# Softmax shift of a windowed attention: from a matmul into the PSUM scores to a VectorE addition on the way to SBUF

## What was changed

The transpose of the maxima, its copy and the selection matmul go. VectorE, right after the two maxima of a tile, adds them to the scores in two operations that read PSUM and write `pw` in SBUF; the exponential works on `pw` in place. The next tile's scores may overwrite `PS` once these additions are done. In TensorE's order (and ScalarE's) the transposes of the first two pieces of the next tile (its k) move ahead of the transposes of the weights, and the first half of the v projection moves ahead of the first MLP matmuls.

```diff
@@ TensorE @@
-                        pe.wait_ge(exp_done, n)
+                        pe.wait_ge(shift_done, n)
...
-                def turn_max(n):
-                    emptied(pe, ("max", n))
-                    pe.wait_ge(max_done, 2 * n + 2)
-                    nc.tensor.transpose(bank(("max", n))[:, 0:128], nmx[:, :], ident[:, :]).then_inc(turn_done, 1)
-
-                def shift(n):
-
-                    pe.wait_ge(mt_ready, n + 1)
-                    if n == 0:
-                        pe.wait_ge(pick_ready, 1)
-                    for e in range(2):
-                        last = nc.tensor.matmul(PS[e], mt[:, :],
-                                                pick[:, e, :].unsqueeze(2).broadcast_to([32, PAIRS, 2 * WIN]), start=False, stop=True,
-                                                skip_group_check=True)
-                    last.then_inc(shift_done, 1)
...
                     if is_tile(t + 2):
                         project(t + 2, 0)
                         project(t + 2, 1)
-                    if is_tile(t):
-                        turn_max(t)
                     if is_tile(t - 2):
                         turn_result(t - 2, 0)
                         turn_result(t - 2, 1)
-                    if is_tile(t):
-                        shift(t)
                     if is_tile(t + 2):
                         project(t + 2, 2)
                         project(t + 2, 3)
...
                     if is_tile(t - 1):
                         weigh(t - 1)
+                    if is_tile(t + 1):
+                        turn_qk(t + 1, 0)
+                        turn_qk(t + 1, 1)
                     if is_tile(t):
                         weights_across(t, 0)
                         weights_across(t, 1)
                     if is_tile(t + 1):
-                        turn_qk(t + 1, 0)
-                        turn_qk(t + 1, 1)
+                        project_v(t + 1, 0)
                     if job(t, 4) is not None:
                         hidden(job(t, 4), 0)
                     if is_tile(t + 1):
-                        project_v(t + 1, 0)
                         turn_qk(t + 1, 2)
                         turn_qk(t + 1, 3)
@@ VectorE @@
+                def shift(n):
+
+                    dve.wait_ge(max_done, 2 * n + 2)
+                    if n:
+                        dve.wait_ge(turn_done, use[("pt", n - 1, 1)] + 1)
+                        dve.wait_ge(rsum_done, n)
+                    for e in range(2):
+                        last = nc.vector.tensor_tensor(
+                            pw[:, e, :, :], PS[e].rearrange("p (h j) -> p h j", j=2 * WIN),
+                            nmx[:, e * PAIRS:(e + 1) * PAIRS].unsqueeze(2).broadcast_to([128, PAIRS, 2 * WIN]), ALU.add)
+                    last.then_inc(shift_done, 1)
...
                     if is_tile(t):
                         maximum(t)
+                        shift(t)
                     if is_tile(t + 2):
                         if (t + 2) % (SEQS * TPS) == 0:
                             rope_tables(layer_of(t + 2))
                         rotate(t + 2, 0)
                         rotate(t + 2, 1)
@@ ScalarE @@
-                def copy_max(n):
-                    act.wait_ge(turn_done, use[("max", n)] + 1)
-                    if n:
-                        act.wait_ge(shift_done, n)
-                    nc.scalar.activation(mt[:, :], bank(("max", n))[0:32, 0:TILE], ACT.Copy).then_inc(mt_ready, 1)
-
                 def exponentials(n):
                     act.wait_ge(shift_done, n + 1)
-                    if n:
-                        act.wait_ge(turn_done, use[("pt", n - 1, 1)] + 1)
-                        act.wait_ge(rsum_done, n)
-                    nc.scalar.activation(pw[:, :, :, :].rearrange("p e h j -> p (e h j)"), ps[:, 0:2 * CH],
-                                         ACT.Exp).then_inc(exp_done, 1)
+                    both = pw[:, :, :, :].rearrange("p e h j -> p (e h j)")
+                    nc.scalar.activation(both, both, ACT.Exp).then_inc(exp_done, 1)
```

More of the change, by code:

```diff
@@ L1103, in transformer_stage @@
         mask = sb("mask", [128, 2, CH], BF16)
-        pick = sb("pick", [32, 2, PAIRS], F32R)
         xs = sb("xs", [128, L])
@@ L1117, in transformer_stage @@
         kt = sb("kt", [128, PAIRS, WIN + L])
-        nmx = sb("nmx", [128, 128])
-        mt = sb("mt", [32, TILE], F32R)
+        nmx = sb("nmx", [128, 2 * PAIRS])
         pw = sb("pw", [128, 2, PAIRS, 2 * WIN])
@@ L1137, in transformer_stage @@
         zeroed = sem("tr_zeroed")
-        pick_ready = sem("tr_pick_ready")
         wo_loaded = sem("tr_wo_loaded")
@@ L1162, in transformer_stage @@
         max_done = sem("tr_max_done")
-        mt_ready = sem("tr_mt_ready")
         shift_done = sem("tr_shift_done")
@@ L1193, in transformer_stage @@
         MLP_LOADS = 16 * 6
-        CONST_LOADS = 16 * 4
+        CONST_LOADS = 16 * 3
         def is_tile(n):
@@ L1212, in transformer_stage @@
         for t in range(FIRST_PERIOD, PERIODS):
-            if is_tile(t):
-                turns.append(("max", t))
             if is_tile(t - 2):
@@ L1218, in transformer_stage @@
                 turns.append(("out", job(t, 5)))
+            if is_tile(t + 1):
+                turns += [("qk", t + 1, 0), ("qk", t + 1, 1)]
             if is_tile(t):
                 turns += [("pt", t, 0), ("pt", t, 1)]
-            if is_tile(t + 1):
-                turns += [("qk", t + 1, 0), ("qk", t + 1, 1)]
             if job(t, 4) is not None:
@@ L1254, in emptied @@
                 pe.wait_ge(hid_ready, HT * m + i + 1)
-            elif what == "max":
-                pe.wait_ge(mt_ready, m + 1)
             elif what == "pt":
@@ L1343, in _ @@
                 sp.dma_start(mask[:, :, :], w["c_mask"]).then_inc(const_loaded, 16)
-                sp.dma_start(hb[0:32, 0, 0:2 * PAIRS], w["c_pick"]).then_inc(const_loaded, 16)
                 load_mlp(0)
@@ L1690, in maximum @@
                     dve.wait_ge(score_done, n + 1)
-                    if n:
-                        dve.wait_ge(turn_done, use[("max", n - 1)] + 1)
                     for e in range(2):
@@ L1753, in _ @@
                 nc.vector.memset(xs[64:128, 0:1], 0.0)
-                nc.vector.memset(xf[64:128, 0:1], 0.0)
-                nc.vector.memset(nmx[:, :], 0.0).then_inc(zeroed, 1)
+                nc.vector.memset(xf[64:128, 0:1], 0.0).then_inc(zeroed, 1)
                 dve.wait_ge(zeroed, 2)
@@ L1906, in _ @@
                 act.wait_ge(zeroed, 2)
-                nc.scalar.activation(pick[:, :, :].rearrange("p e h -> p (e h)"), hb[0:32, 0, 0:2 * PAIRS],
-                                     ACT.Copy).then_inc(pick_ready, 1)
                 nc.scalar.preload_act_table_set("natural_log_exp_and_others")
@@ L1915, in _ @@
                         square(t + 2, 1)
-                    if is_tile(t):
-                        copy_max(t)
                     if is_tile(t - 2):
@@ L1925, in _ @@
                         square(t + 2, 3)
-                    if is_tile(t):
-                        copy_weights(t, 0)
-                        copy_weights(t, 1)
                     if job(t, 4) is not None:
@@ L1933, in _ @@
                         copy_qk(t + 1, 1)
+                    if is_tile(t):
+                        copy_weights(t, 0)
+                        copy_weights(t, 1)
+                    if is_tile(t + 1):
+                        copy_v(t + 1, 0)
                     if job(t, 4) is not None:
@@ L1936, in _ @@
                     if is_tile(t + 1):
-                        copy_v(t + 1, 0)
                         copy_qk(t + 1, 2)
@@ L2318, in constants @@
     t["c_mask"] = np.ascontiguousarray(np.tile(m, (1, 1, PAIRS))).astype(bf)
[L2320 to L2324, removed]
     half = np.arange(0, DH, 2, dtype=f)
```

## What the kernel has to compute

```python
qkv = x @ Wqkv                                  # x: tokens shifted by one in half the features
q, k, v = split heads
q = l2norm(q) * qs;  k = l2norm(k) * ksc
q = q * cos * scale + rotate_half(q) * sin * scale
k = k * cos * inv   + rotate_half(k) * sin * inv
sim = jnp.einsum('bhwie,bhwje->bhwij', bq, bk2) * QK_SCALE     # 32 queries, 64 keys in a window
sim = jnp.where(mask, -jnp.finfo(sim.dtype).max, sim)
attn = jax.nn.softmax(sim, -1)
out = jnp.einsum('bhwij,bhwje->bhwie', attn, bv2)
return out @ Wo
```

## Baseline

| | before |
|---|---|
| median of 3 runs | 4449.71 us (4449.33 to 4450.36) |
| profiled execution, its own time | 4453.36 us |
| its span in the profile | 4451.3 us |
| TensorE matmul busy, whole span | 3982.7 us (89%) |
| VectorE busy, whole span | 3161.9 us (71%) |
| ScalarE busy, whole span | 2691.3 us (60%) |
| GpSimd busy, whole span | 2434.7 us (55%) |
| stretch 1600 to 3400 us: TensorE busy | 1700.33 us of 1800 |
| same stretch: VectorE busy | 1346.40 us of 1800 |
| same stretch: granted TensorE clock | 1.00 |

### One profiled run, no edit

One profiled execution on the slowest core, in us unless ns is written; L12 is line 12 of the kernel. 1 busy time (PEld: TensorE's weight loads), 2 busy tenths in 40 slices (PEclk: granted clock), 3 DMA queues, 4 the chain that ended last, 5 costly groups with the idle time before them and its releaser, 6 DMA issues. The chain is left out here.

```text
span 4451.3 us, 161745 instructions
## 1 busy us (share of the span) xinstructions
PE 3982.7 (89%) x69962; PEld 2703.1 (61%) x70154; DVE 3161.9 (71%) x4790; ACT 2691.3 (60%) x4870; POOL 2434.7 (55%) x2168
## 2 busy tenths in 40 slices
PE   7789999999999999999999999999999994588887
PEld 5567666666766676666667666766666662122223
DVE  5577777777777777777777777777777765477755
ACT  5456666666666666666666666666666653266655
POOL 3476566666666666666666666666665651211105
PEclk9899999999999999999999999999999997599978
DMA  1123222232223322223222232322222220211100
GB/s 45 35 72 82 65 64 65 70 90 67 68 61 77 79 74 65 64 70 84 70 67 69 66 87 62 76 60 73 68 66 65 66 70 29 36 30 25 27 9 24
DMA packets 163974, 271.58 MB, mean 61 GB/s; under 512 B 40260, under 2 KB 49476, under 8 KB 162244
## 3 DMA queue, kind: packets, MB, share of 16 engines
q1 hardware_dynamic: 163272, 261.26, 23.8%
HBM read 23.84 MB, written 4.19 MB: 6 GB/s over the span
## 5 line engine op out<-in xcount | busy, mean ns | idle before, releaser
L1390 POOL TENSOR_TENSOR tr_qm<-tr_qm,tr_qn 128x1024 f32<-128x1024 f32 x384 | 910.6, 2378 | 377.8 <-DVE tr_qn L1677 375.8
L1800 ACT ACTIVATE tr_sqr<-ps 128x512 f32<-128x512 f32 x768 | 458.1, 597 | 603.2 <-PE ps L1455 570.5
L1384 POOL TENSOR_TENSOR tr_qm<-tr_qm,tr_rn 128x1024 f32<-128x1024 f32 x384 | 723.4, 1906 | 15.1
L1455 PE MATMUL ps<-tr_whi,tr_xhi 128*128 128x512 f32 x1152 | 559.9, 486 | 27.6 <-POOL tr_xlo L1399 14.6
L1674 DVE TENSOR_TENSOR tr_qm<-ps,tr_rope 128x512 f32<-128x512 f32 x768 | 524.3, 683 | 40.0 <-ACT tr_sqr L1800 33.7
L1677 DVE TENSOR_TENSOR tr_qn<-ps,tr_rope 128x512 f32<-128x512 f32 x768 | 522.0, 680 | 0.0
L1558 PE MATMUL ps<-ident,tr_qm 128*128 128x128 f32 x3072 | 432.5, 281 | 56.1 <-ACT tr_pt L1826 47.9
L1694 DVE TENSOR_REDUCE tr_nmx<-ps 128x8 f32<-128x512 f32 x384 | 247.4, 686 | 325.7 <-PE ps L1497 325.7
L1826 ACT ACTIVATE tr_pt<-ps 128x512 f32<-128x512 f32 x384 | 209.4, 595 | 428.8 <-PE ps L1525 428.8
L1685 DVE TENSOR_REDUCE tr_ss<-tr_sqr 128x16 f32<-128x1024 f32 x384 | 463.6, 1207 | 0.0
L1455 PE MATMUL ps<-tr_wlo,tr_xhi 128*128 128x512 f32 x1152 | 459.6, 399 | 0.3 <-issue 0.3
(11 more groups left out here) (242 smaller groups left out, 8162.2 us busy)
## 6 DMA issues: line engine op xcount, KB each, us to landing
tr_v<-tr_tv SPq DMA_DIRECT2D x1152, 128.0 KB
tr_v<-tr_tv SPq DMA_DIRECT2D x672, 64.0 KB
tr_wraw<-in_tr_wqkv SPq DMA_DIRECT2D x6, 1536.0 KB
tr_xs<-xa SPq DMA_DIRECT2D x48, 128.0 KB, 2.5
tr_xf<-xa SPq DMA_DIRECT2D x48, 128.0 KB, 2.3
tr_xs<-xa SPq DMA_DIRECT2D x48, 127.8 KB, 3.0
tr_xf<-xa SPq DMA_DIRECT2D x48, 127.8 KB, 2.3
sm_qs<-sm_hi SPq DMA_DIRECT2D x64, 64.0 KB
```

Source lines behind the costliest of these rows:

```text
L1384: nc.gpsimd.tensor_tensor(x, x, rn[:, n % 2, i, :].unsqueeze(2).broadcast_to([128, HEADS, DH]), ALU.mult).then_inc(scaled, 1)
L1390: nc.gpsimd.tensor_tensor(x, x, qn[:, 2 * i:2 * i + 2, :], ALU.add).then_inc(add_done, 1)
L1455: last = nc.tensor.matmul(out, x[:, par, tokens], wt[:, col:col + CH], start=(k == 0), stop=(k == 2))
L1800: nc.scalar.activation(sqr[:, i, :], PK[i % 2], ACT.Square).then_inc(sq_done, 1)
```

## On the chip

Change in run time: +6.2%.

The kernel after takes 4721.81 us (median of 4 runs, 4713.82 to 4730.32) against 4449.52 us beside it: a ratio of 1.0615 (95% interval 1.0595 to 1.0636), 272 us slower. The forecast was slower, 4590 us; the time lies outside its range.

A forecast was written before the change was run, and what follows sets the result against it. TensorE sets the pace, with VectorE right behind it in one segment per tile; additions lengthen that segment by likeliest 0.73 us, times 192 tiles 140 us, with nothing for reordering: 4590 us, between 4520 and 4640.

The forecast's parts named there:

- the sign: Whole kernel: slower by over 0.2%, chance 0.86; within 0.2%, 0.04; faster by over 0.2%, 0.10.
- The chain of one tile: Segment from first projection: maxima, additions, rotations, projections in turn; weighted sums near 2015.5 instead of 2014.69, about 0.8 us later.
- I count 0.5 to 0.8 us, likeliest 0.73: Growth per tile of the segment from first projection to weighted sums; times 192 tiles, 140 us.
- the discount for instruction issue: In TensorE's wait, instruction issue may catch up and return some of about 0.8 us, leaving 0.5 to 0.8 us.
- the granted clock of 1.00: TensorE's clock in the transformer stage, 1600 to 3400 us, quoted from the kernel before; no clock loss counted.
- I count nothing for: Reordering in an MLP period: takes waits away at one place, makes them at another; counted as no time.
- The strongest rival: Rotations keep ahead of TensorE; segment shrinks 0.9 us per tile, giving 4277 us; faster by over 0.2% had chance 0.10.
- twice 426 ns: TensorE's two selection matmuls per tile, 426 ns each, taken away; about 0.85 us of matmuls shed, more for waits.

## Review

### Why the forecast had the sign and the chain right, and the size half

The main cause of the 272 us: VectorE's two additions per tile (686 ns each, 1.29 us for both) stand ahead of the two rotations for which TensorE's third and fourth projections wait, and TensorE has nothing else to do there. Its wait for the rotations grew from 7.3 to 315.4 us in the stretch from 400 to 3650 us. With the additions left out, 247 of the 272 us went; with them moved behind those two rotations and nothing else changed, 167 us went; with a third one at the same place the kernel took 169 us more.

In what follows the segment of a tile runs from the start of the first projection behind the scores to the start of the weighted sums; means are per tile over the same 184 of the 192 tiles of each trace.

**The chain of one tile (maxima, additions, first rotation, third projection, second rotation, fourth projection, weighted sums): right.** The third projection was put at 4.2 us after the first, the fourth at 5.4 and the weighted sums at 6.1; a usual tile shows 3.97, 5.17 and 6.07, where the kernel before has 5.30 for the last.

**The size, "I count 0.5 to 0.8 us, likeliest 0.73", times 192 tiles, 140 us, and nothing beside it: this step failed.** The measured growth per tile is 1.10 us in the segment (6.00 to 7.10) and 0.39 us in the rest of the period (12.04 to 12.43), together 286 us over 192 tiles, near the 272 (traces and medians are different runs). It divides as follows.

- The chain itself grew by 0.85 us in segments that saw no lower clock, 163 us. Nothing of the discount for instruction issue, which was to catch up during the wait, shows: stalls put down to issue in the weighted sums grew from 18.4 to 42.5 us over 400 to 3650 us.
- The segment's other 0.25 us, 48 us in all, had no term. They lie in tiles that ran partly at the lower clock, and in the five periods that project the first tile of a new layer, where VectorE's making of the rotation tables now falls under GpSimd's long multiplications and the segment takes 12.1 us instead of about 7.6 (some 18 us beyond the chain's own growth).
- The rest of the period, 75 us, had no term either. TensorE was busy 0.28 us longer per tile with the same matmuls (11.22 to 11.50 us), which goes with the lower clock, and idle 0.12 us longer.

**The clock: a term that was missing.** The forecast took the granted clock of 1.00 as given. With a wait in every tile it fell to 1.2 GHz in many short stretches, 256 us of the stage against 31 before; the rows of the kernel before could not show that, for TensorE hardly waited there. Filling the wait with five matmuls per tile whose results nobody uses brought 181 of these us back to 2.4 GHz and the kernel to 4683.73 us, 38 us less than without them. The mean segment went from 7.10 to 6.94 us and TensorE's busy time in the rest of the period from 11.50 to 11.32, but its idle time there rose from 0.93 to 1.03. The Trainium skill, "TensorE: Matmul & The Clock Gate", section "HAM oscillation — how this bites in real kernels", prices time under the throttle at one half of it, and would make 90 us of those 181, an estimate; the 38 us measured, net of the waits that grew meanwhile, are under half of that, so here the measurement decides. Its section "A second HAM failure mode: psum-queue depth-cycling" says that frequent short idling between groups of matmuls can be enough to bring the clock down; the trace agrees, with waits of 1.44 us and 0.23 us in a usual tile.

**"I count nothing for" the reordering: right.** The kernel before with only the new order took 4446.76 us, a ratio of 0.9998.

**The strongest rival, that the segment "shrinks by what TensorE sheds", 0.9 us per tile: it did not happen, not even without the additions.** With no addition at all the segment shrank by 0.21 us on average and TensorE stood 134.0 us waiting for the rotations: VectorE already set the pace of this segment, right behind TensorE. What TensorE shed was also less than twice 426 ns: in the timeline of before the two selection matmuls overlap and last 0.69 us together. And the rest of the period grew without the additions too, from 12.04 to 12.40 us, so that even then the kernel was slower than before (ratio 1.0050). The forecast had no such term. This growth is nearly all idle time of TensorE (0.81 to 1.12 us), and it is not there with the new order alone, so it comes with the removal of TensorE's transpose and matmuls, of ScalarE's copy, or with the bank turns that went with them. Part of it are issue stalls in the weighted sums (56.2 us against 18.4). Why these grow was not found. How much of it is also in the kernel with the additions, where TensorE's idle time in the rest grew by 0.12 us only, is not shown.

**What is left open.** With the additions behind the rotations some 80 us more than without additions remain (4555.26 against 4474.73 us). Two places hold nearly all of it in the traces. Segments with an MLP output take 8.75 us against 7.64, about 50 us over 45 of them: TensorE's new wait is there, 35.5 us over 400 to 3650 us, for a bank that VectorE reads out later. And periods in which an MLP job starts have a rest of 16.20 us against 15.76, about 20 us, with a longer wait for ScalarE's k copies (57.2 us against 42.1 over 400 to 3650 us). No run took these two away.

### What to carry to other kernels

An engine that is busy for 71% on average can have no slack in the one segment where the busiest engine waits for it: look at what stands between its input and the next thing that somebody waits for, and put new work behind that. Before counting work taken off an engine as a gain, ask which release comes next: if it is at most a few tenths of a microsecond away, as here, the relief becomes waiting. And a wait that comes back in every tile may cost more than its length, since the clock can fall with it, as it did here (256 us at the lower level against 31).

### What the runs showed of the hardware that was not expected

- Doing more was faster: five matmuls per tile without any use, in a wait that lasts 1.44 us, took 38 us off (4721.81 to 4683.73 us), with the granted clock up from 0.97 to 0.99 over 400 to 3650 us.
- The exponential of 128x1024 takes 1068 ns from SBUF in place, where it took 1030 ns from PSUM, and VectorE's addition out of PSUM with one broadcast operand takes 686 ns for 128x512, as its neighbours do; the cost was where the additions stand, not the form of their operands.
- Two operations of VectorE from SBUF to SBUF (128x256 and 128x128) took 2.12 and 1.98 us while GpSimd multiplied 128x1024 twice, and 0.47 and 0.29 us in the kernel before, where only short operations of GpSimd ran beside them. VectorE's rotations, which read PSUM, kept their 0.68 us beside the same multiplications in the kernel before.
- TensorE's stalls put down to issue rose in the bursts of 128 small matmuls of the weighted sums when work elsewhere was taken away from it (18.4 us before, 56.2 us without additions, over 400 to 3650 us); the traces do not settle why.
